# Last two output tiles through VectorE, and four changes of order, in an attention and ternary feed-forward kernel

## The diff under test

The magnitudes of the first sequence move one tile later, so that tile 0 has none and tile 15 has two. In the head, ScalarE makes its four copies of the first half of M before the last three casts of Wk. In a tile, both halves of V are copied out before the normalisation of tile t-2. VectorE computes the first token scales at tile 56, not at tile 63. The last two output tiles leave the path of the others: GpSimd fetches their residual early, VectorE multiplies, adds and takes the statistics, GpSimd computes the factors, ScalarE normalises.

```diff
@@ slot_pieces
     if s == 0:
-        return [("A", i)]
+        return [("A", i - 1)] if 0 < i < 15 else [("A", 14), ("A", 15)] if i else []
@@ gpsimd
+            def y_residual(yt):
+                w.wait_ge(*slot("yo", yt - 4))
+                e.dma_start(ob[yt % 4][:, :], d_x2[128 * yt:128 * yt + 128, :]
+                            ).then_inc(slot("ob", yt)[0], 16)
...
                         for yt in (m // 4 - 2, m // 4 - 1):
-                            stage_of(yt)
-            for yt in (4 * LASTU + 2, 4 * LASTU + 3):
-                y_mean(yt)
-            for yt in (4 * LASTU + 2, 4 * LASTU + 3):
-                y_normal(yt)
+                            if yt < LAST2:
+                                stage_of(yt)
+                if n == STEPS - 4:
+                    for yt in (LAST2, LAST2 + 1):
+                        y_residual(yt)
+            for k in range(2):
+                w.wait_ge(S["vY"], 4 * k + 4)
+                normal("gN", 3 * (NTT + k), k)
@@ vector
-                if t == NTT - 1:
+                if t == NTT - 8:
                     unit_scales(0)
...
+            w.wait_ge(S["gN"], 3 * NTT)
+            for k in range(2):
+                yt = LAST2 + k
+                o = ob[yt % 4]
+                if k == 0:
+                    w.wait_ge(S["pY"], 2 * LASTU + 2)
+                else:
+                    w.wait_ge(S["pF2"], 2 * 16 * (LASTU + 1))
+                w.wait_ge(*slot("ob", yt))
+                w.wait_ge(S["vF"], 6 * LASTU + 6)
+                e.scalar_tensor_tensor(
+                    o[:, :], bank(4 + 2 * k, 2), scale2[LASTU % 2][:, 2 + k:3 + k], o[:, :],
+                    OP.mult, OP.add).then_inc(S["vY"], 1)
+                w.wait_ge(S["vY"], 4 * k + 1)
+                e.bn_stats(st12[k][:, 0:6], o[:, 0:512]).then_inc(S["vY"], 1)
+                e.bn_stats(st12[k][:, 6:12], o[:, 512:1024]).then_inc(S["vY"], 1)
+                link("vY", 4 * k + 3, e.bn_aggr(mv[k], st12[k][:, :]))
@@ scalar
-                if n in (0, 2, 4):
-                    key_cast(5 + n // 2)
+                if n == 6:
+                    for k in range(5, 8):
+                        key_cast(k)
...
-                early = 1
-                for u in units[0:early]:
+                for u in units[0:2]:
                     ring_out(u)
                 if t >= 2:
                     x_norm(t - 2)
-                for u in units[early:early + 1]:
-                    ring_out(u)
...
-                for u in units[early + 1:]:
+                for u in units[2:]:
                     ring_out(u)
...
-                            stage_of(yt)
+                            if yt < LAST2:
+                                stage_of(yt)
+            for k in range(2):
+                yt = LAST2 + k
+                w.wait_ge(S["gN"], 3 * (NTT + k) + 3)
+                e.activation(ob[yt % 4][:, :], ob[yt % 4][:, :], AF.Identity, bias=nmr[k],
+                             scale=rstd[k]).then_inc(S["aY"], 1)
+                y_store(yt)
```

More of the change, by code:

```diff
@@ L244, in build_program @@
         "pHead pRing pS pA pMean pSx pF1 pTm pBc pF2 pY pC0 "
-        "vCast aCast vHead vInit vS vL vU vE vT vM vF vQ vSx vTern vMean "
+        "vCast aCast vHead vY vInit vS vL vU vE vT vM vF vQ vSx vTern vMean "
         "aHead aRing aS aN aTap aSilu aSx aSx0 aC0 aSq aMax aYe aY1 aY2 aY aAbs "
@@ L267, in build_program @@
     LASTU = NSEQ * NSB - 1
+    LAST2 = NTT - 2
     def evicted(u):
@@ L1150, in _ @@
                         for yt in (y0, y0 + 1):
-                            y_out(yt)
+                            if yt < LAST2:
+                                y_out(yt)
                 P = n - 1
```

## The computation

```python
x = _layernorm(x + attn(x))                 # causal, one head of 1024
x = _layernorm(x + ffn(x))
# attn: Q = x Wq; K = x Wk; V = x Wv; softmax(Q K^T / 32) V
# ffn:
h = bit_linear(x, w1)                       # activations to 8 bit by row, weights to {-1, 0, 1} / scale
h = depthwise_conv1d(h)                     # 3 taps along the sequence
h = silu(h)
return bit_linear(h, w2)
# weight_quant: scale = 1 / mean(|w|);  x: [32, 2048, 1024], w1: [4096, 1024], w2: [1024, 4096]
```

## Baseline

| what | value |
|---|---|
| time, median of 3 runs | 2990.58 us (2850.72 to 3213.45) |
| the profiled execution, its own time | 2852.13 us |
| span of its slowest core (all eight) | 2850.5 us (2842.5 to 2850.5) |
| mean granted TensorE clock, each core | 0.99 |
| TensorE busy | 2762.7 us, 97% |
| VectorE busy | 2282.0 us, 80% |
| ScalarE busy | 1592.6 us, 56% |
| GpSimd busy | 539.6 us, 19% |
| chain that ended last | PE 80%, DVE 8%, issue 5%, ACT 2%, DMA 2% |

### Profiler output for the unedited kernel

One profiled execution on the slowest core, in us unless ns is written; L12 is line 12 of the kernel. 1 busy time (PEld: TensorE's weight loads), 2 busy tenths in 40 slices (PEclk: granted clock), 3 DMA queues, 4 the chain that ended last, 5 costly groups with the idle time before them and its releaser, 6 DMA issues.

```text
span 2850.5 us, 44925 instructions; the slowest of 8 cores (2842.5 to 2850.5 us)
## 1 busy us (share of the span) xinstructions
PE 2762.7 (97%) x13201; PEld 1273.1 (45%) x13201; DVE 2282.0 (80%) x2909; ACT 1592.6 (56%) x2239; POOL 539.6 (19%) x1050
## 2 busy tenths in 40 slices
PE   7999999999999988999999999999999999999997
PEld 3444444444444433444444444444444444444443
DVE  1554666587687699898998998988989989989880
ACT  2543543332332275666766666666667766667653
POOL 0100100100000011222222322222223223222221
PEclk9999999999999999999999999999999999999998
DMA  9976888786596523546655656566466555565546
GB/s 225 258 198 175 232 242 250 182 237 192 155 256 196 148 59 111 152 141 163 166 159 158 162 151 173 142 173 173 143 159 171 156 159 161 153 174 141 149 137 184
DMA packets 329343, 492.87 MB, mean 173 GB/s; under 512 B 158720, under 2 KB 175360, under 8 KB 320784
## 3 DMA queue, kind: packets, MB, share of 16 engines
q1 hardware_dynamic: 284672, 370.46, 45.1%
q0 software_dynamic: 26000, 52.43, 11.4%
q10 hardware_dynamic: 18432, 67.12, 6.0%
HBM read 381.88 MB, written 92.28 MB: 166 GB/s over the span
## 4 chain that ended last, share of the span: by engine, by line
PE 80%; DVE 8%; issue 5%; ACT 2%; DMA 2%; POOL 1%; SPq 1%; DVEq 0%; ACTq 0%; POOLq 0%
PE ps L720 27%; PE ps L699 25%; PE ps L646 7%; PE ps L628 7%; PE ps L571 6%; PE ps L562 6%; DVE H L914 2%; DVE hs L861 2%; DVE HQ L894 2%; DVE x2b L818 1%; PE ps L577 1%; DMA wst<-wk 0%; ACT H L1160 0%; DMA wst<-wq 0%; DMA stage<-w1t 0%
## 5 line engine op out<-in xcount | busy, mean ns | idle before, releaser
L699 PE MATMUL ps<-XQ,w1r 128*128 128x512 bf16 x4096 | 933.2, 381 | 8.2 <-DVE hs L861 8.0
L720 PE MATMUL ps<-w2r,HQ 128*128 128x512 fp8e4 x4096 | 925.1, 380 | 4.1 <-ACT ob L1021 3.6
L914 DVE SCALAR_TENSOR_TENSOR H<-hs,convw,H 128x512 f32<-128x512 f32 (+1 forms) x1024 | 699.0, 744 | 2.2 <-ACT H L1135 1.3
L699 PEld LDWEIGHTS ps<-XQ,w1r 128*128 128x128 fp8e4 x4096 | 401.1, 98 | 491.7 <-issue 22.0
L720 PEld LDWEIGHTS ps<-w2r,HQ 128*128 128x128 bf16 x4096 | 400.9, 98 | 484.8 <-issue 11.6
L1160 ACT ACTIVATE H<-H,convb 128x512 f32<-128x512 f32 x512 | 340.4, 712 | 338.3 <-DVE H L914 338.1
L861 DVE TENSOR_TENSOR hs<-ps,sxb 128x1024 f32<-128x1024 f32 x256 | 312.0, 1219 | 106.7 <-PE ps L699 103.5
L1135 ACT ACTIVATE H<-hs,convw 128x512 f32<-128x512 f32 x512 | 338.6, 708 | 43.3 <-DVE HQ L897 16.7
L486 POOL COPY hs<-carry 128x4 f32<-128x4 f32 x192 | 172.5, 898 | 960.9 <-DVE H L914 960.9
L997 ACT CAST V<-ps 128x512 bf16<-128x512 f32 x128 | 74.6, 583 | 454.8 <-PE ps L562 454.3
L927 DVE TENSOR_TENSOR macc<-macc,abuf 128x1024 f32<-128x1024 f32 x240 | 292.1, 1217 | 5.1 <-ACT abuf L1170 5.0
(11 more groups left out here) (90 smaller groups left out, 1967.0 us busy)
## 6 DMA issues: line engine op xcount, KB each, us to landing
w2r<-w2q_s SPq DMA_DIRECT2D x512, 256.0 KB, 3.0
w1r<-w1q_s SPq DMA_DIRECT2D x256, 256.0 KB, 2.9
xres<-x SPq DMA_DIRECT2D x64, 512.0 KB, 5.1
stage<-w1t SPq DMA_DIRECT2D x32, 1024.0 KB, 8.3
x_s<-x2b ACTq DMA_DIRECT2D x64, 512.0 KB, 5.3
stage<-w2t SPq DMA_DIRECT2D x32, 1024.0 KB, 7.6
ob<-x_s POOLq DMA_DIRECT2D x64, 512.0 KB, 7.7
y<-ob ACTq DMA_DIRECT2D x64, 512.0 KB, 3.8
```

Source lines behind the costliest of these rows:

```text
L699: mm = e.matmul(bank(2 * half + c), w1r[k % 8][:, cd * 256 + c * 128:cd * 256 + (c + 1) * 128], XQ[u % 2][:, cd * 512:(cd + 1) * 512], sta ...
L720: mm = e.matmul(bank(4 + 2 * q + h), HQ[:, c * 512 + tok:c * 512 + tok + 128], wc[:, h * 512:(h + 1) * 512], start=(c == 0), stop=(c == NH ...
L914: e.scalar_tensor_tensor(o[:, 0:m], hv[:, c * 514 + k:c * 514 + k + m], convw[:, 3 * ch + k:3 * ch + k + 1], o[:, 0:m], OP.mult, OP.add).t ...
```

## Expected

TensorE, busy for 97% of the span, was taken to bound the kernel. The terms 7.5 + 4.5 + 2.5 + 5 - 6 gave 13.5 us off the profiled 2852 us: 2838 us, range 2829 to 2850 us.

## Timing with the edit

The kernel now needs 0.51% less time.

| | before | after |
|---|---|---|
| time, median | 2921.19 us (6 runs, 2848.52 to 3266.94) | 2836.65 us (6 runs, 2832.68 to 3017.3) |
| the profiled execution, its own time | 2852.13 us | 2836.59 us |
| span of the slowest core; mean of the eight | 2850.5; 2845.8 us | 2835.0; 2829.1 us |
| mean granted TensorE clock | 0.990 to 0.991 | 0.992 to 0.994 |

The ratio is 0.9949, with a 95% interval of 0.9933 to 0.9965: half a per cent faster, which the verdict by 2% calls the same. The medians contain disturbed executions, which the ratio leaves out; 2852.13 and 2836.59 us are the two to compare.

A forecast was written before the change was run, and what follows sets the result against it.

The forecast's parts named there:

- The end: After the last output matmul: the 14.6 us chain shortens by fetching the residual beforehand; about 7.5 us saved.
- The token scales: First token scales, put eight tiles ahead: TensorE's 4.1 us wait and the slow clock behind it go, about 4.5 us.
- the slow clock behind that gap: Behind TensorE's 4.1 us wait for the first token scales: the slow clock goes too, together about 4.5 us.
- The head: Copies of M: casts between them make most of TensorE's 3.4 us of waits; about 2.5 us saved.
- The order of the V copies: Q units' 6.7 us wait for V copies comes from the normalisation between the two copies; 5 us saved.
- Given back: Doubled sums cause a second transpose wait near tile 16, like tile 31's 3.6 us; later exponentials lengthen both; 6 us lost.
- The later exponentials: In the tiles: each comes about 1.3 us later, behind the second copy and the normalisation, lengthening both transpose waits.
- The strongest way to be slower: Later exponentials delay transposes in most of 64 tiles, some 80 us, about 2920 us; slower by over 2%: 0.03.

## Looking back

### Why the forecast time came out and one of its terms did not

The forecast was 2838 us, 13.5 us off a profiled 2852 us; the change took that execution to 2836.59 us, ratio 0.9949 (0.9933 to 0.9965). The main cause is work taken off TensorE's path in three places: the end of the kernel (7.6 us), the head (4.7 us) and the first token scales (4.1 us of waiting). The order of the copies, meant as a fourth, gained nothing and by itself cost time.

- **The end, forecast 7.5 us: right.** After the last matmul the old path evicted, waited 6.25 us for a DMA that accumulates, and summed twice on ScalarE. With the residual fetched beforehand and the statistics on VectorE, the stretch from the last matmul to the end fell from 18.4 to 10.8 us. With the old end put back alone, it rose to 18.7 us and the ratio to 0.9982 (0.9971 to 0.9994). The length of the new chain was read from the same instructions in an attention tile (5.85 us) and came out at 5.8 us.
- **The token scales, forecast 4.5 us: the wait was right, the clock gave nothing.** TensorE's wait of 4.1 us went. The forecast's other 0.4 us was for the slow clock behind that gap. That clock did rise, from 0.70 to 0.84 up to 1.00 over 10 us, but on the core looked at TensorE then waited 5.48 us for VectorE instead of 3.81 us, and the stretch up to the second product stayed at 142.1 and 142.2 us. Under the new order of copies the wait for the scales would have been 5.8 us, as it is where the scales were late again and in the kernel before with that order alone.
- **The head, forecast 2.5 us: too small.** TensorE's waits for copies of M fell from 3.0 to 0.2 us, about as forecast, but the term left out the clock: with the waits, the granted clock from 30 to 50 us was below full speed on seven of eight cores (0.83 on three, 0.91 on four), without them 1.00 on all; on one core, 58 matmuls at 0.26 us became 64 at 0.22 us. The head was shortened by 4.7 us on the mean of the cores.
- **The order of the V copies, forecast 5 us gained: wrong, and this is the step that failed.** The forecast booked TensorE's wait for V copies, 6.7 us on its slowest core, as time won once the normalisation no longer stood between the two copies. The wait went (5.9 us as a mean), but the waits for the transposes of P grew from 1.5 to 8.8 us. TensorE, let off at one place, waits at the next. With the order put into the kernel before alone, the time rose to 1.0025 (1.0014 to 1.0036) and the waits for transposes to the same 8.8 us; with everything but the order, the ratio was 0.9926 (0.9907 to 0.9946).
- **Why the transposes had no slack: two causes, the second in part argued.** In short tiles in which VectorE also makes ternary weights, its round sets the pace: with one ternary pass taken away these tiles came 12.1 us apart and not 13.2, and 2.2 us of the waits went (tiles 38 and 52). In others the transposes land late by what else is being moved: 11.4 us in tile 34, beside a load of 1 MB, and 2.7 us in tile 33 without it. No run took such a load away.
- **Given back, forecast 6 us: about the right size, at the wrong place.** The doubled weight sums of tile 15 were to cost a wait like that of tile 31, 3.6 us. That wait of 3.6 us was one core's; on the other seven it was 0.7 to 1.3 us, and the new one in tile 15 was 1.45 us at most. With the sums put back alone, transposes still cost 7.1 us. Most of the 7.3 us given back is the order's, spread over tiles 2, 3, 18, 34, 38, 52 and 53. The later exponentials, 1.3 us each in the forecast, were there (on the six cores with whole records, the time from an exponential's start to TensorE's arrival at its values fell by 1.1 us in the median tile), but the forecast let them lengthen two waits only. It also gave the later sums no gain: with them put back, ScalarE waited for the first piece of w1, which had not landed when the shorter head was over, and TensorE waited 2.8 us behind it.
- **The strongest way to be slower**, later exponentials delaying the transposes of most of 64 tiles for 80 us, did not come: the mechanism is there, but in nine tiles of the slowest core, for 11.2 us in all, since the others there have 2 to 15 us of slack.

That the sum came within 2 us of the measured time is in part luck. The 5 us gained and the 6 us given back were two sides of one effect and nearly cancelled, in the forecast as in the run (5.9 and 7.3 us of waits). What the change took off beyond the forecast is mainly the head's 2.2 us above its term and 1.4 us in the stretch of the second product, whose cause was not found.

With the order alone the time rose by 0.25%, about 7 us, and TensorE's waits by about 3 us. The difference is scatter over the cores: device time is the slowest core's, and over the executions that the ratio counts the mean span rose by 3.5 us and that of the slowest core by 7.0 us. The waits for transposes differ from core to core (5.3 to 13.0 us), where those for V copies hardly did (5.3 to 7.6 us). What makes them differ stays open.

### What to carry to other kernels

Before a wait is counted as a gain, look at the next thing that the same engine waits for, and at who sets the pace of the loop: where another engine's round is as long as the loop, an earlier copy only moves the wait. Price a new chain by the same instructions elsewhere in the trace. Where gaps on TensorE go, count the matmuls behind them at the clock that they then get, up to the next wait for another engine. When an early stretch is made shorter, look for loads that land no earlier than they did.

### What the runs showed of the hardware

A DMA transpose of P took between 2.3 and 14.7 us from issue to landing in the two traces, with a median of 4.4 to 5.0 us by core. A tile's first one took 9.3 us as a median when a 1 MB load was under way, 4.0 to 4.4 us otherwise.

Short gaps went with a lower clock. With four waits of 3.0 us in all in the head, the granted clock over the 20 us from 30 us on was 0.83 on three cores, 0.91 on four and 1.00 on one. With those waits in the head the mean was below full speed on 17 of 20 cores (the kernel before, the order alone, and four cores of the kernel with the old head), and without them on none of 36 cores of five kernels. The head lost 1.9 us beside the waits themselves (4.7 less 2.8); the mean clock of 0.89 over 20 us makes it about 2.2 us, an estimate.
